# Masked 16-head attention: two key tiles' value products in one unit, and the output copy two units sooner

## The edit

In the masked layer both key tiles' products of a pair are made in the unit in which the first was made before (unit 4u + 5), instead of in units 4u + 5 and 4u + 7. Two visits now fall in one unit, so `visits` holds lists. The copy of `O` moves from after the exponential of unit 4 of the next slot to after that of unit 2, and the reciprocal (`invert`) and the output tiles (`y`) of all but the last slot or batch come one unit sooner in the script. The unmasked layer keeps its schedule.

```diff
--- before.py
+++ after.py
@@ -904,12 +904,12 @@
                 if b or p:
                     script.append((UNITS * (G * (b - 1) + 2 * p + 2 + h) + 14, 2, ("v", b, p, h)))
         for q in range(QT):
-            script.append((UNITS * G * (b + 1) + (13 + q if b < B - 1 else 7), 2, ("y", b, q)))
+            script.append((UNITS * G * (b + 1) + ((12 if masked else 13) + q if b < B - 1 else 7), 2, ("y", b, q)))
     for s in range(SLOTS):
-        script.append((UNITS * (s + 1) + (7 if s < SLOTS - 1 else 4), 2, ("invert", s)))
+        script.append((UNITS * (s + 1) + ((6 if masked else 7) if s < SLOTS - 1 else 4), 2, ("invert", s)))
         for u in range(4):
             for kk in range(2):
-                visits[UNITS * s + 4 * u + 5 + 2 * kk] = (s, u, kk)
+                visits.setdefault(UNITS * s + 4 * u + 5 + (0 if masked else 2 * kk), []).append((s, u, kk))
     script = sorted(script, key=lambda e: e[:2])
     only_dve = ("split", "stats", "negate", "invert")
     ring = [j for j in first + [e[2] for e in script] if j[0] not in only_dve]
@@ -1268,8 +1268,8 @@
                         scores_of(w)
                     for j in now[:1]:
                         fill(j)
-                    if w in visits:
-                        products(*visits[w])
+                    for visit in visits.get(w, ()):
+                        products(*visit)
                     for j in now[1:]:
                         fill(j)
 
@@ -1293,7 +1293,7 @@
                     if w >= NE:
                         act.wait_ge(pv_s, (w - NE) // 4 + 1)
                     act.activation(ex[:, n % NE, :], scores[w % 2], ACT.Exp, scale=scale).then_inc(s_exp, 1)
-                    if s and n == 4:
+                    if s and n == (2 if masked else 4):
                         take(s - 1)
                 take(SLOTS - 1)
```

## The computation

```python
def _L2_xattn_ref(query, key, value, attn_mask, Wq, Wk, Wv, Wo):
    B, S, DIM, H = (4, 512, 256, 16)
    HD = DIM // H                          # 16: a narrow head
    q, k, v = heads(query @ Wq.T), heads(key @ Wk.T), heads(value @ Wv.T)
    logits = jnp.einsum('bhqd,bhkd->bhqk', q, k) * HD ** (-0.5)
    mask = attn_mask[None, None, :, :]
    weights = jax.nn.softmax(jnp.where(mask, logits, -1000000000.0), axis=-1)
    weights = weights * mask.astype(weights.dtype)
    weights = weights / jnp.maximum(weights.sum(axis=-1, keepdims=True), 1e-09)
    out = jnp.einsum('bhqk,bhkd->bhqd', weights, v)
    return out.transpose(0, 2, 1, 3).reshape(B, S, DIM) @ Wo.T
```

## Where the time went without the edit

| | |
|---|---|
| time, median of 3 runs | 3147.22 us (3146.82 to 3158.6) |
| profiled execution, its own time | 3142.89 us |
| its span in the trace | 3141.1 us |
| TensorE matmul busy | 2796.9 us (89%) |
| VectorE busy | 1526.3 us (49%) |
| ScalarE busy | 1142.2 us (36%) |
| value products of L2 (L1242), first and last start | 1436.5 to 2005.9 us |

### Its profile

How to read it: one execution, slowest core, us unless ns; L and a number is a source line. 1 busy time by engine, 2 the same in 40 slices (tenths; PEclk the granted TensorE clock), 3 DMA queues, 4 the chain that set the end, 5 groups by cost and what they waited for, 6 DMA issues and landing times. The chain is left out here.

```text
span 3141.1 us, 42969 instructions
## 1 busy us (share of the span) xinstructions
PE 2796.9 (89%) x14983; PEld 1674.4 (53%) x15036; DVE 1526.3 (49%) x3810; ACT 1142.2 (36%) x2197; POOL 853.5 (27%) x732
## 2 busy tenths in 40 slices
PE   8999868999996899968999999729899999969998
PEld 5555422333333799923333333317655656659997
DVE  4222467877883111177777777271265555440111
ACT  1122322645654233203444444422155444423332
POOL 2000013123101333322121200013257465533332
PEclk9999987999997899969999999859899999979998
DMA  3000024432312899743232230152300000029997
GB/s 119 0 1 1 8 60 80 61 71 54 66 22 62 289 320 322 245 110 76 38 65 45 55 50 5 56 219 37 98 7 4 4 1 1 1 98 338 321 319 213
DMA packets 226227, 309.44 MB, mean 99 GB/s; under 512 B 33060, under 2 KB 176444, under 8 KB 226012
## 3 DMA queue, kind: packets, MB, share of 16 engines
q1 hardware_dynamic: 205516, 273.12, 30.6%
q0 software_dynamic: 20496, 33.57, 4.6%
HBM read 259.10 MB, written 46.66 MB: 97 GB/s over the span
## 5 line engine op out<-in xcount | busy, mean ns | idle before, releaser
L1366 DVE CUSTOM_DVE_ANT_0 PS<-PS,L2a_biasq 128x512 f32<-128x512 f32 x512 | 346.2, 711 | 124.3 <-PE PS L1174 124.0
L1295 ACT ACTIVATE L2a_ex<-PS 128x1024 f32<-128x1024 f32 x256 | 261.4, 1025 | 315.0 <-PE PS L1230 309.5
L1369 DVE TENSOR_REDUCE L1a_mx<-PS 128x1 f32<-128x512 f32 x512 | 326.2, 683 | 55.3 <-PE PS L1174 52.2
L1295 ACT ACTIVATE L1a_ex<-PS 128x1024 f32<-128x1024 f32 x256 | 254.5, 1023 | 235.6 <-PE PS L1227 234.7
L3177 POOL TENSOR_SCALAR L3a_sm<-L3a_sm,L3a_rs 128x128 f32<-128x128 f32 (+3 forms) x256 | 273.9, 1093 | 190.0 <-DVE L3a_rs L3420 185.2
L1227 PE MATMUL PS<-L2a_qst,L2a_kst 99*128 99x512 bf16 x512 | 199.1, 389 | 7.2 <-DMA L2a_qst<-L2a_nT 3.7
L1174 PE MATMUL PS<-L1a_kst,L1a_qst 96*128 96x512 bf16 x512 | 185.7, 399 | 13.7 <-DMA L1a_qst<-L1a_q_parts 12.4
L1174 PE MATMUL PS<-L2a_kst,L2a_qst 96*128 96x512 bf16 x512 | 184.9, 402 | 7.7 <-DVE L2a_mx L1366 5.4
L1230 PE MATMUL PS<-L2a_biask,identb 128*128 128x512 bf16 x459 | 176.7, 385 | 0.0
L1901 ACT ACTIVATE L1f_hT<-PS,L1f_b 128x128 f32<-128x128 f32 x312 | 89.3, 368 | 220.5 <-PE PS L1859 220.5
L1901 ACT ACTIVATE L3f_hT<-PS,L3f_b 128x128 f32<-128x128 f32 x312 | 89.3, 368 | 189.4 <-PE PS L1859 189.3
(11 more groups left out here) (579 smaller groups left out, 4956.5 us busy)
## 6 DMA issues: line engine op xcount, KB each, us to landing
L1f_w<-in_L_ffn_w_dram SPq DMA_DIRECT2D x78, 1024.0 KB, 8.1
L3f_w<-in_L_ffn_expert_w_dram SPq DMA_DIRECT2D x78, 1024.0 KB, 8.0
L1a_kst<-L1a_k_parts SPq DMA_DIRECT2D x96, 128.0 KB, 4.5
L2a_kst<-L2a_k_parts SPq DMA_DIRECT2D x96, 128.0 KB, 4.2
L2f_w<-in_L_ffn_fc1s_dram SPq DMA_DIRECT2D x8, 1024.0 KB
L2f_w<-in_L_ffn_fc2s_dram SPq DMA_DIRECT2D x8, 1024.0 KB
L1a_k_parts<-L1a_parts SPq DMA_DIRECT2D x8, 768.0 KB, 3.5
L1a_qst<-L1a_q_parts SPq DMA_DIRECT2D x96, 64.0 KB, 5.2
```

The source lines that it names most:

```text
L1295: act.activation(ex[:, n % NE, :], scores[w % 2], ACT.Exp, scale=scale).then_inc(s_exp, 1)
L1366: ins = dve.tensor_tensor_reduce(o, o, biasq[:, q, half * 512:(half + 1) * 512], 1.0, -3e38, ALU.add, ALU.max, mx[:, q, h, half:half + 1])
L1369: ins = dve.reduce_max(mx[:, q, h, half:half + 1], o, AX.X)
```

## Measured

Run time stayed within half a per cent, down by 0.46%.

The changed kernel takes 3134.55 us (median; 3129.59 to 3137.58), the kernel before 3147.02 us. The ratio is 0.9954, 95% interval 0.9934 to 0.9974: about 0.46% faster, just within half a per cent. The profiled execution took 3131.87 us with a span of 3130.1 us.

The account below looks back on a forecast made before the run. The prediction took TensorE to bound the masked attention. Merging was to save 13 us, at most 14, and the earlier copy 2 us, 15 us in sum with little off for new waits: 3132 us, range 3121 to 3146.

Parts of the forecast that it names:

- TensorE bounds the layer: Masked attention, steady part: TensorE busy 39.53 of 40 us at clock 1.00, so product-block time is paid in full.
- A block pays entry and exit of about 0.2 us: Each product block on TensorE pays 0.18 to 0.22 us besides its rounds; merging over 64 pairs saves 13 us, at most 14.
- The earlier copy removes 0.13 us in 15 slots: A slot's first product block no longer waits for the output copy, starting after 0.31 instead of 0.44 us; saves 2 us.
- I take off little for new waits: Three product-free units in a row: little deducted from the 15 us, as VectorE has a quarter of its time free.
- The slower rival: Three product-free units: full ring, TensorE waits about 0.5 us in 64 rounds, net loss 0.3 us each, 3166 us; slower chance 0.07.

## Afterwards

### Why the prediction was right in its time and wrong in its cause

The prediction gave 3132 us (3121 to 3146) for merging two product blocks into one and copying the outputs sooner; the kernel took 3134.6 us against 3147.0 (ratio 0.9954, 0.9934 to 0.9974). The number holds by luck, as its explanation doesn't: two things that it left out, a loss of about 19 us and a gain of about 17 us, cancelled.

In this layer a slot is the work on four heads of one batch, in 16 units; TensorE's score matmuls for the row maxima, its transposes and projections go through a ring of three PSUM banks that VectorE empties in order, while the product blocks need no bank of it.

**Main cause.** The measured gain comes from the reciprocal of the softmax sums (with the output tiles) being one unit sooner in VectorE's script, not from the merging. With the merging alone the kernel took 3151.6 us (ratio 1.0015, 1.0000 to 1.0030), with the merging and the earlier copy of the outputs 3151.4 us (1.0020, 1.0005 to 1.0035), and with the reciprocal, the output tiles and the copy one unit sooner but no merging 3125.9 us (0.9924, 0.9898 to 0.9950). The sooner reciprocal lets GpSimd's divisions (1.26 to 1.29 us each) run and end before VectorE's five small operations on the row maxima, which TensorE waits out once per slot. These take 1.02 us alone; in the kernel before they took 1.84 to 2.01 us beside one division and 2.77 to 3.03 us beside two, and with the sooner reciprocal and no merging 1.02 us and, in the slots of two divisions, 1.21 to 2.23 us (the three slots in which GpSimd splits a projected chunk beside them stayed at 2.8 us or more, one rose from 2.76 to 4.73 us). That kernel's wait of TensorE fell from 19.7 to 12.2 us, all its idle time in the layer from 30.9 to 19.4 us, and what it lost at the lower clock from 10.3 to 5.7 us; 11.5 + 4.6 = 16 us are most of the 17.5 us by which the layer became shorter. Reciprocal and output tiles were not moved apart, so their shares stay open; the output tiles touch only three of the 16 slots. Nor was the reciprocal moved without the earlier copy that feeds it; the copy alone gave nothing on top of the merging.

Point by point:

- **TensorE bounds the layer: right as far as it was traced.** What the layer gained or lost showed in its waits and its clock, in the kernel without the merging 16 of 17.5 us.
- **A block pays entry and exit of about 0.2 us, and merging pays it once, 13 to 14 us: right in itself.** A block of 16 matmuls costs 1.95 us against 2 x 1.08 us, and four units take 7.19 us against 7.44 us: 0.21 to 0.25 us in each of 64 pairs, 13 to 16 us.
- **The earlier copy removes 0.13 us in 15 slots, 2 us: right in nearly all.** Before, the first block of a slot started 0.44 us behind its forerunner in 12 of 15 slots, 0.31 us in two and 1.1 us in the last; with the earlier copy it is 0.31 us in all. In the time these 2 us can't be seen (3151.6 and 3151.4 us).
- **"I take off little for new waits": the step that failed.** It looked at VectorE's average load (29.87 of 40 us busy) and at the ring of three banks in the steady units. But once a slot VectorE negates the maxima with its five operations and empties no bank meanwhile, and the unit in which TensorE waits for that has lost its product block, 1.08 us of work that needs no bank. With the merging alone the wait went from 19.7 to 32.3 us, and 16.8 instead of 10.3 us were lost at the lower clock: 12.6 + 6.5 = 19 us, more than the 13 to 16 us that the merging saves.
- **The sooner reciprocal was treated as a detail: the second miss.** Added to the merging and the copy, it takes the time from 3151.4 to 3134.6 us.
- **The slower rival, 0.5 us of waiting in each of 64 rounds from a full ring: didn't happen in the rounds.** The steady rounds of four units ran at 7.19 us. But once a slot the ring is what TensorE waits for: the transposes of the maxima started 0.05 to 0.06 us after VectorE had emptied a bank behind its five operations, and only 0.15 us after these where no bank was to be emptied. With the transposes moved one unit later on the changed kernel, their wait fell from 27.0 to 2.8 us and the time stayed at 3134.6 us, because TensorE stopped at the next job of the ring instead, for up to 1.4 us at score matmuls and up to 4.0 us at projections.

That the place of the block decides was shown most plainly by putting both visits into unit 4u + 7 instead of 4u + 5 and nothing else: 3111.2 us (0.9893, 0.9875 to 0.9911), a wait of 5.1 us and no time at the lower clock. How much of those 36 us is the cover and how much the shifted phase of GpSimd against VectorE wasn't separated by a run. By an estimate from the waits, the cover of about 1.9 us in each slot leaves 8 us of the 32.3 us of waiting that the merging alone had, against the 5.1 us measured, so most of the wait's fall is the cover's.

Two behaviours of the chip stand behind this. The first is the halt of VectorE: an operation with two SBUF inputs that takes 0.17 us alone lasted 0.99 us and ended with GpSimd's division, while the reduction just ahead of it, with one SBUF input, took its usual 0.19 us beside the same division. The Trainium skill, SBUF — State Buffer, section "Who interferes with whom", states this: "A DVE instruction with two SBUF inputs contends with a GpSimd instruction that reads SBUF". The trace agrees, with those numbers. The second is the clock: behind waits of 1.67, 1.71, 2.87 and 3.60 us the matmuls came at half their pace (0.42 us from one to the next instead of 0.22 us, granted clock 0.50, 1.2 instead of 2.4 GHz). Behind every wait of 1.28 us, and behind single ones of 2.27 us in the changed kernel and 2.35 us in the kernel before, they did not, so the length of one wait alone doesn't decide it. The Trainium skill, TensorE: Matmul & The Clock Gate, section "What's actually happening", names the same two levels and puts the lower one down to idling. The traces agree on the levels, and in this layer each stretch at the lower one began during a wait or soon behind one, but not each wait was followed by one.

### What to carry to other kernels

Before a block of work is moved or merged, look at what it covers where it stood: list the places at which its engine waits for a chain on another engine (here once per slot), and keep the block right ahead of the worst. A short operation on a critical chain should be read against everything GpSimd does at that moment; if its duration stretches to the end of a GpSimd operation, shift one of the two before touching the bounding engine. And when a change has several parts, run them apart: here the merging was worth nothing where it was put, and the one-unit shift beside it more than the whole.

### What the runs showed of the hardware

- VectorE operations with two SBUF inputs of 16 elements per partition lasted up to 1.99 us in the kernel before and 2.12 us in one run, instead of 0.17 us, while GpSimd worked on SBUF, recorded as busy time. A profile's busy share hides such waits.
- Some waits of TensorE well below 3 us were followed by a stretch at 1.2 GHz (the shortest was 1.67 us, with the merging alone), others up to 2.35 us were not. One chain of that kind, 3.60 us of waiting and then 3.57 us for matmuls that need 1.82 us, cost over 5 us at one place.
- A block of fp32 matmuls on four column groups costs about 0.2 us more than its rounds when it stands between bf16 matmuls on the whole array (1.08 us for two rounds, 1.95 us for four, which is 0.435 us a round and 0.21 us on top; other lengths weren't run).
